# Score products of 64 rows on both halves of the array, in a transformer block on one Trainium2 core

## The chip, the cores and the metric

The kernel runs on one core of one Trainium2 chip, as one program. The metric is the device time of that program in microseconds. Three runs of the kernel before took 1164.08, 1166.16 and 1169.51 us; the median is 1166.16 us.

## The reference

Four batches of 4096 image positions and 128 text rows of width 256 go through a tokenizer, attention with 64 landmarks (16 heads of 16) and a routed FFN of eight experts.

```python
theta = jnp.linspace(0.0, 2.0 * jnp.pi, 16)             # tokenizer: two numbers per position
re = jnp.cos(delta_path / 2); im = jnp.sin(delta_path / 2) * jnp.sin(2 * chi_path)
acc = jnp.prod(re + 1j * im, axis=-1)
h = jnp.concatenate([jnp.stack([acc.real, acc.imag], -1) @ kernel + bias, txt], axis=1)
q, k, v = heads(layernorm(h) @ Wqkv + bqkv); q = q * scale
q_l, k_l = mean of q, k over 64 groups of 66 rows
attn1 = softmax(q @ k_l.T); attn2 = softmax(q_l @ k_l.T); attn3 = softmax(q_l @ k.T)
out = attn1 @ (pinv(attn2, 6 iterations) @ (attn3 @ v))
h = h + out @ Wout + bout
h = h + routed_ffn(layernorm(h))                        # top 2 of 8 experts
```

Each image row of `h` is fixed by two numbers. After layernorm it is a combination of four fixed vectors, so all score products of an image row contract over a few coefficients and not over 256 columns.

## The kernel before

The coefficients of a batch's 4096 positions lie transposed in `coef_t` (bfloat16, 128 partitions), split into three bfloat16 parts so that products are accurate. `g1` holds the landmark keys folded with the weights (for attn1), `g3` the landmark queries (for attn3), each as 128 rows by 1024 columns: 16 heads of 64 landmarks. A score product is one matmul of 128 rows with 512 columns into one bank of PSUM (`ps`, eight banks).

For each batch there are four stages.

1. **Setup.** Coefficients are transposed, landmarks formed, `g3` and `g1` multiplied out (L1504), copied by ScalarE (L749), and split in parts by VectorE (L905 to L907).
2. **Landmark stage.** A list, `plan()` (from L361), sets the order of work for TensorE, VectorE and ScalarE alike. It mixes the iterations of the inverse (`pinv`, L1593, with copies L782 and L1099 to L1106) with the attn3 scores. The score work has two passes. In a unit, scores of a head couple against 512 or 1024 positions go to PSUM (L1526) and VectorE takes their maxima (L1056 over two banks, `wide`; L1066 over one, `single`). In a tile, the scores of 128 positions less the maxima go to PSUM (L1549), ScalarE takes exps (L762 one bank, L774 two banks) and `pv` sums them with the coefficients (L1580). The first half of the heads (units) comes in the first stage, together with the inverse; then, mixed, the first half's tiles with the second half's units and the rest of the inverse; last, the second half's tiles.
3. **Nine chunks.** Eight of 512 positions and one of 128 text rows. In a chunk k TensorE issues scores (L1716, two couples at a time into banks 2 and 3), the scores by rows of the next chunk (`row_scores`, L1687, banks 0 and 1), the values (L1733, L1737), and the projection of chunk k-2 (L1751, L1753, bank 6, four tiles of 128 rows in two pairs). ScalarE takes the exps (L817), and copies values (L823) and projected rows (L830). VectorE takes the row maxima (L1138), the reciprocals, normalises chunk k-1 (L1175), and copies the transposed maxima into `coef_t` (L1143), where the next chunk's scores wait for them. VectorE also does, between its steps in a chunk, work for the routed FFN or for the next batch's tokens (`own`).
4. **Tail.** The last projections. Between batch 2 and batch 3 the FFN runs (L1846 to L1890).

The engines run their own queues in the order written; an instruction waits for counts of semaphores. What matters here: `row_scores` waits for `s1m_used` (VectorE has read the row scores before, the banks being single); the first tile of each projected pair waits for `o_ready` (both groups normalised) and for `out_ready` (ScalarE has copied the pair before, bank 6 being single); scores of a chunk wait for `m1t_sb` (maxima copied).

## Time and profile before

| what | value |
|---|---|
| median of three runs | 1166.16 us |
| the profiled execution | 1166.95 us, span 1165.1 us |
| mean granted clock of TensorE | 0.975 |
| busy: TensorE, VectorE, ScalarE, GpSimd | 89%, 62%, 46%, 21% of the span |
| chain that ended last | TensorE 70%, VectorE 19%, ScalarE 5%, issue 4%, DMA 1% |

The span is the time from the first to the last instruction that the profiler saw; 1.85 us of the profiled time lie around it. The chain is followed back from the last instruction, at each step to what released it. Busy TensorE is not TensorE at its peak: matmuls are pipelined, and a record lasts longer than the distance to the next one's start. In a timeline a row with x2 covers two instructions, and the bracket holds the idle time of the engine before it and what ended it.

### The profile page before, as it was taken

What the parts mean: (1) busy time and instruction counts of PE and PEld (TensorE: products, weight loads), DVE (VectorE), ACT (ScalarE), POOL (GpSimd) and SP (SyncE); (2) the same over time, 40 slices, a digit from 0 to 9 for tenths busy, and PEclk for the clock granted to TensorE, in tenths of its full rate; (3) what the DMA queues carried; (4) which work ended last, traced back from release to release, by engine and by line L of the source; (5) the groups of instructions that cost most, each with busy time, mean ns of one, the idle gap of its engine ahead of it and who ended that gap; (6) DMA issues with size and microseconds to landing.
All of it is one profiled execution on the core that took longest, in us unless ns stands there. A gap on an engine that the chain in (4) does not pass through costs nothing.

```text
span 1165.1 us, 22638 instructions
## 1 busy us (share of the span) xinstructions
PE 1042.6 (89%) x9696; PEld 566.6 (49%) x9696; DVE 725.5 (62%) x1193; ACT 530.3 (46%) x919; POOL 247.2 (21%) x349
## 2 busy tenths in 40 slices
PE   3678998999888997998789989999999989998998
PEld 0456443445655433446465334455666655533445
DVE  7769635875596448774786368842323378627884
ACT  1043565554335554552345645544333323564453
POOL 6514000000550000002660004602445210002210
PEclk9989999999889999999799999999999989999999
DMA  8000000001200001003030003325666310002322
GB/s 335 5 1 2 3 1 1 37 38 56 82 2 2 2 1 37 37 37 120 1 92 2 1 1 113 134 83 168 198 219 203 132 33 2 2 1 65 117 100 78
DMA packets 27919, 74.10 MB, mean 64 GB/s; under 512 B 5285, under 2 KB 6569, under 8 KB 27562
## 3 DMA queue, kind: packets, MB, share of 16 engines
q1 hardware_dynamic: 19754, 48.52, 11.5%
q0 software_dynamic: 8064, 24.13, 6.5%
q8 instruction: 77, 1.26, 0.5%
q14 instruction: 24, 0.20, 0.1%
HBM read 36.45 MB, written 36.18 MB: 62 GB/s over the span
## 4 chain that ended last, share of the span: by engine, by line
PE 70%; DVE 19%; ACT 5%; issue 4%; DMA 1%; POOL 0%; SPq 0%; DVEq 0%; ACTq 0%
PE ps L1593 9%; PE ps L1753 9%; PE ps L1580 5%; PE ps L1549 5%; PE ps L1687 5%; PE ps L1526 4%; PE ps L1733 4%; PE ps L1861 4%; PE ps L1877 4%; PE ps L1737 4%; PE ps L1716 3%; DVE m3part L1056 3%; DVE m3part L1066 2%; DVE m L1138 2%; PE ps L1751 2%
## 5 line engine op out<-in xcount | busy, mean ns | idle before, releaser
L1138 DVE TENSOR_REDUCE m<-ps 128x16 bf16<-128x1024 f32 x132 | 160.8, 1218 | 80.1 <-PE ps L1687 79.9
L817 ACT ACTIVATE prob<-ps 128x512 f32<-128x512 f32 (+1 forms) x288 | 147.4, 560 | 116.4 <-PE ps L1716 99.0
L1593 PEld LDWEIGHTS ps<-arena 64*64 64x64 f32 x3840 | 122.6, 139 | 45.2 <-issue 23.3
L1593 PE MATMUL ps<-arena 64*64 64x64 f32 x3840 | 133.2, 225 | 11.6 <-ACT arena L752 6.5
L782 ACT ACTIVATE arena<-ps 128x512 f32<-128x512 f32 x96 | 57.0, 597 | 120.5 <-PE ps L1593 120.5
L1526 PE MATMUL ps<-coef_t,g 128*128 128x512 bf16 x256 | 88.5, 407 | 20.9 <-DVE m3part L1056 13.6
L1066 DVE TENSOR_REDUCE m3part<-ps 128x1 f32<-128x512 f32 x128 | 81.1, 684 | 36.4 <-PE ps L1526 36.4
L429 POOL TENSOR_TENSOR arena<-xb,sb_const 128x512 f32<-128x512 f32 x7 | 7.7, 1096 | 404.9 <-DMA xb<-x 404.6
L762 ACT ACTIVATE prob<-ps 128x512 f32<-128x512 f32 x128 | 72.2, 596 | 43.0 <-PE ps L1549 42.3
L1549 PE MATMUL ps<-g,coef_t 128*128 128x512 bf16 x264 | 85.0, 382 | 6.7 <-DVE g L1082 3.6
L877 ACT ACTIVATE prob<-ps 128x512 f32<-128x512 f32 x96 | 52.0, 595 | 79.6 <-PE ps L1861 79.6
L1716 PE MATMUL ps<-coef_t,g 128*128 128x512 bf16 (+1 forms) x288 | 85.9, 366 | 1.4
L1687 PE MATMUL ps<-g,coef_t 128*128 128x512 bf16 x256 | 77.0, 383 | 4.8 <-DVE m L1138 4.8
L823 ACT ACTIVATE u_sb<-ps 128x512 f32<-128x512 f32 (+1 forms) x72 | 40.6, 564 | 83.3 <-PE ps L1737 83.3
L1056 DVE TENSOR_REDUCE m3part<-ps 128x1 f32<-128x1024 f32 x64 | 74.8, 1216 | 2.8 <-PE ps L1526 2.5
L1733 PE MATMUL ps<-prob,z_bd 128*32 128x512 f32 (+1 forms) x576 | 74.0, 567 | 0.1
L1737 PE MATMUL ps<-prob,sb_const 128*32 128x512 f32 (+1 forms) x576 | 73.0, 557 | 0.0
L1753 PE MATMUL ps<-wo,o_even 128*128 128x256 f32 x272 | 70.3, 381 | 2.3 <-ACT out_sb L830 2.3
L774 ACT ACTIVATE prob<-ps 128x1024 f32<-128x1024 f32 x64 | 62.4, 1021 | 20.8 <-PE ps L1549 20.7
L693 POOL DMA_INDIRECT arena<-y_dram,arena x32 | 31.1, 971 | 176.8 <-DVE arena L1302 152.5
L1580 PE MATMUL ps<-prob,cf 128*32 128x512 f32 x512 | 68.2, 605 | 0.0
L1753 PE MATMUL ps<-wo,arena 128*128 128x256 f32 x256 | 66.6, 385 | 0.0
(289 smaller groups left out, 1617.3 us busy)
## 6 DMA issues: line engine op xcount, KB each, us to landing
out<-out_sb SPq DMA_DIRECT2D x32, 512.0 KB, 2.6
rows_dram<-o_even SPq DMA_DIRECT2D x12, 512.0 KB, 8.3
y_dram<-prob SPq DMA_DIRECT2D x12, 512.0 KB, 3.3
arena<-out SPq DMA_DIRECT2D x6, 512.0 KB, 5.3
ql_bd<-rows_dram SPq DMA_DIRECT2D x6, 512.0 KB, 5.3
kl_bd<-rows_dram SPq DMA_DIRECT2D x6, 512.0 KB, 5.0
arena<-out SPq DMA_DIRECT2D x8, 256.0 KB, 3.1
out<-arena SPq DMA_DIRECT2D x8, 256.0 KB, 2.0
```

Source lines behind the costliest of these rows:

```text
L817: act.activation(p1[:, g, pp, 0:w], ps[:, 2 + pp % 2, 0:w], ACT.Exp).then_inc(S["p1_ready"], 1)
L1056: ins = dve.tensor_reduce(m3part[:, u // 4, u % 4:u % 4 + 1], ps[:, bank:bank + 2, :].rearrange("p a c -> p (a c)"), AX.X, ALU.max)
L1138: dve.tensor_reduce(m1[:, j, :], ps[:, 0:2, :].rearrange("p a (h c) -> p (a h) c", c=LM), AX.X, ALU.max).then_inc(S["s1m_used"], 4 if text ...
L1526: return pe.matmul(ps[:, bank, :], g3[:, 128 * p:128 * p + 128], coef_t[:, 512 * k:512 * k + 512], start=True, stop=True)
L1549: ins = pe.matmul(ps[:, bank, :], coef_t[:, 128 * n:128 * n + 128], g3[:, 512 * i:512 * i + 512], start=True, stop=n < NT)
L1580: ins = pe.matmul(ps[32 * q:32 * q + 32, 5, :], cf[:, n, :], p3[:, n % 8, :], start=g == 0, stop=g == NT // 4 - 1 and q > 0, skip_group_ch ...
L1593: ins = pe.matmul(pinv_bank(i)[r, n, :], lhs[r, n, :], rhs[r, n, :], start=True, stop=True)
L1687: ins = pe.matmul(ps[:, i, :], coef_t[:, ds(512 * k + 128 * j, 128)], g1[:, 512 * i:512 * i + 512], start=True, stop=True)
L1716: ins = pe.matmul(o, g1[:, 128 * p:128 * p + 128], coef_t[:, ds(512 * k, w)], start=True, stop=not text)
L1733: pe.matmul(ps[32 * q:32 * q + 32, (4, 7)[g], 0:w], z_bd[:, 4 * g + q, :], p1[:, g, q, 0:w], start=True, stop=True)
L1737: ins = pe.matmul(ps[32 * q:32 * q + 32, 5, 0:w], sb_const[:, a:a + 32], p1[:, g, q, 0:w], start=g == 0, stop=g == 1, skip_group_check=True)
L1753: ins = pe.matmul(o, o_sb[par][:, g, 128 * j:128 * j + 128], wo[:, g, :], start=text and g == 0, stop=g == 1)
```

## The change

The coefficients lie twice in `coef_t`, in rows 0 to 63 and again in rows 64 to 127, and `g1` and `g3` are 128 rows by 512 columns: heads are dealt to the two halves. A score product has 64 rows, and the pairs of products (lower half, upper half) go to two banks. Row maxima are written into columns of the coefficient table, and the transposed table is copied back with all 128 rows. In the landmark stage units are 17 of two banks for either half of the heads (before: 17 of two banks and 33 of one), tiles come in pairs of positions for both halves with one exp of 1024 columns. Units of the second half have banks 3 and 4 alone, tiles of the first half banks 6 and 7 alone. The setup has two g products, copies and splits in place of four (or eight). In a chunk the order of TensorE and VectorE is written anew; ScalarE's is as before. Parts of the coefficients for the next batch move by one chunk, from 6 and 7 to 7 and 8.

```diff
@@ plan (units, tiles; v counts the second half's units)
-            first_part += [("max", 0), steps[9], ("single", 0), ("single", 1), ("shift", 0)]
+            first_part += [("max", 0), steps[9], ("unit", 1, 0), ("shift", 0)]
...
-            for n in range(TILES):
-                mixed.append(("tile", n))
-                if n % 4 == 1 and n >= 5:
-                    mixed.append(("pv", 0, n // 4 - 1))
+            for m in range(HALF_EXPS):
+                mixed.append(("tiles", 0, m))
+                if m % 2 == 0 and m >= 2:
+                    mixed.append(("pv", 0, m // 2 - 1))
@@ ScalarE, setup
-                    for r in (slice(0, 32), slice(64, 128)):
-                        ins = act.activation(g[r, 512 * half:512 * half + 512], ps[r, bank, :], ACT.Copy)
+                    act.activation(g[:, :], ps[:, bank, :], ACT.Copy).then_inc(S["g_first"], 1)
@@ VectorE, start
-            dve.tensor_copy(g1[32:64, :], con("negind")[32:64])
@@ VectorE, row_max and max_rows
-                dve.tensor_reduce(m1[:, j, :], ps[:, 0:2, :].rearrange("p a (h c) -> p (a h) c", c=LM), AX.X,
+                halves = tc[:, 4 * k + j, :].rearrange("p (a c) -> p a c", a=2)
+                dve.tensor_reduce(halves[:, :, MAXROW:MAXROW + 8], ps[:, 0:2, :].rearrange("p a (h c) -> p a h c", c=LM), AX.X,
                                   ALU.max).then_inc(S["s1m_used"], 4 if text else 1)
...
-                dve.tensor_copy(coef_t[MAXROW:MAXROW + H, ds(512 * k, w)], psb(0)[MAXROW:MAXROW + H, 0:w]).then_inc(
-                    S["m1t_sb"], 1)
+                dve.tensor_copy(coef_t[:, 512 * k:512 * k + w], psb(0)[:, 0:w]).then_inc(S["m1t_sb"], 1)
@@ TensorE, unit and tiles
+                        for e in range(2):
+                            r = half_rows(e)
+                            ins = pe.matmul(ps[:, bank + e, :], g3[r, half_cols(p)], coef_t[r, 512 * k:512 * k + 512],
+                                            start=True, stop=True)
...
+                def scores3(n, i, e, bank):
+                    r = half_rows(e)
+                    o = ps[:, bank + e, 256 * (n % 2):256 * (n % 2) + 256]
+                    ins = pe.matmul(o, coef_t[r, 128 * n:128 * n + 128], g3[r, 256 * i:256 * i + 256],
+                                    start=True, stop=n < NT)
@@ TensorE, row_scores
+                if k and j == 0:
+                    pe.wait_ge(S["m1t_sb"], C9 * b + k)
                 for i in range(2):
-                    ins = pe.matmul(ps[:, i, :], coef_t[:, ds(512 * k + 128 * j, 128)], g1[:, 512 * i:512 * i + 512],
+                    r = half_rows(i)
+                    ins = pe.matmul(ps[:, i, :], coef_t[r, 512 * k + 128 * j:512 * k + 128 * j + 128], g1[r, :],
                                     start=True, stop=True)
@@ TensorE, chunk
+            def chunk(b, k, par, w):
+                text, before = k == CH, k >= 2
+                def next_rows(j):
+                    if j == 0 and k + 2 == CH:
+                        text_row_scores(b)
+                    elif j == 0 and k + 2 < CH:
+                        row_scores(b, k + 2, 0)
+                    elif j and k + 1 < CH:
+                        row_scores(b, k + 1, j)
+                pe.wait_ge(S["m1t_sb"], C9 * b + k + 1)
+                scores(b, k, 0, (0, 1), w, text)
+                next_rows(1)
+                if k == 0:
+                    landmark_values(b, 1)
+                if before:
+                    project(b, k - 2, par, 0, (0, 1))
+                scores(b, k, 0, (2, 3), w, text)
+                next_rows(2)
+                if k == 0:
+                    mixed_values(b, 1)
+                if before:
+                    project(b, k - 2, par, 1, (0,))
+                scores(b, k, 1, (0, 1), w, text)
+                next_rows(3)
+                values(b, k, 0, w)
+                scores(b, k, 1, (2, 3), w, text)
+                if k < CH:
+                    max_rows(b, k + 1, 1 if k + 1 == CH else 4)
+                if before:
+                    project(b, k - 2, par, 1, (1,))
+                values(b, k, 1, w)
+                next_rows(0)
@@ VectorE, chunk
+                if k + 1 < CH:
+                    row_max(b, k + 1, 1, False)
                 if prev:
                     turn_denominators(b, k - 1, 512)
...
                     turn_reciprocals(b, k - 1, 1, 512)
                     normalise(b, k - 1, 0, 1 - par, 512)
-                if nxt:
-                    max_rows(b, k + 1, P if text_next else 512)
-                if between:
-                    between()
+                if k < CH:
+                    max_rows(b, k + 1, P if k + 1 == CH else 512)
+                if k + 2 <= CH:
+                    row_max(b, k + 2, 0, k + 2 == CH)
                 if prev:
                     normalise(b, k - 1, 1, 1 - par, 512)
+                between()
```

TensorE in chunk 2 of batch 0, before: L1716 are scores, L1687 row scores, L1751 and L1753 a projected tile.

```order
L1716 MATMUL ps<-coef_t,g1 128x512 [waits p1_ready,m1t_sb]
L1716 MATMUL ps<-coef_t,g1 128x512 [waits p1_ready]
L1687 MATMUL ps<-g1,coef_t 128x512 [waits s1m_used]
L1687 MATMUL ps<-g1,coef_t 128x512
L1751 MATMUL ps<-res_w,coef_t 128x256 [waits out_ready,o_ready]
L1753 MATMUL ps<-wo,arena 128x256 x2
L1716 MATMUL ps<-coef_t,g1 128x512 [waits p1_ready] x2
L1751 MATMUL ps<-res_w,coef_t 128x256
L1753 MATMUL ps<-wo,arena 128x256 x2
L1687 MATMUL ps<-g1,coef_t 128x512 [waits s1m_used]
```

The same chunk in the changed kernel (L1730 scores, L1698 row scores, L1765 and L1767 a tile), from the scores on:

```order
L1730 MATMUL ps<-coef_t,g1 128x512 [waits p1_ready,m1t_sb]
L1730 MATMUL ps<-coef_t,g1 128x512 [waits p1_ready]
L1698 MATMUL ps<-g1,coef_t 128x512 [waits s1m_used]
L1698 MATMUL ps<-g1,coef_t 128x512
L1765 MATMUL ps<-res_w,coef_t 128x256 [waits out_ready,o_ready]
L1767 MATMUL ps<-wo,o_even 128x256 x2
L1765 MATMUL ps<-res_w,coef_t 128x256
L1767 MATMUL ps<-wo,o_even 128x256 x2
L1730 MATMUL ps<-coef_t,g1 128x512 [waits p1_ready] x2
L1698 MATMUL ps<-g1,coef_t 128x512 [waits s1m_used]
L1698 MATMUL ps<-g1,coef_t 128x512
L1765 MATMUL ps<-res_w,coef_t 128x256 [waits out_ready,o_ready]
```

The first row scores of the next chunk have left for the end of the chunk before, the row scores that follow the first score pair are now the second ones, the second tile stands before the scores of couples 2 and 3, and the third tile stands before the second group's scores.

VectorE in a middle chunk, before: L1149, L1155 and L1163 turn the denominators, L1138 are row maxima, L1175 normalises, L1143 copies the maxima.

```order
L1149 STREAM_TRANSPOSE d_sb<-ps 128x512 [waits ud_pe]
L1138 TENSOR_REDUCE m1<-ps 128x16 [waits s1m_pe]
L1155 RECIPROCAL rd<-d_sb 128x64 [waits d_ready]
L1138 TENSOR_REDUCE m1<-ps 128x16 [waits s1m_pe] x2
L1163 STREAM_TRANSPOSE r_all<-rd 128x512 [waits rd_ready]
L1138 TENSOR_REDUCE m1<-ps 128x16 [waits s1m_pe]
L1163 STREAM_TRANSPOSE r_all<-rd 128x512
L1175 TENSOR_TENSOR arena<-r_all,u_sb 128x512 [waits out_ps,u_ready,rt_ready]
L1143 COPY coef_t<-ps 16x512 [waits m1t_ps]
L1175 TENSOR_TENSOR arena<-r_all,u_sb 128x512 [waits u_ready,rt_ready]
```

VectorE in a middle chunk of the changed kernel (L1153 row maxima, L1189 normalises, L1158 copies):

```order
L1153 TENSOR_REDUCE arena<-ps 128x2x8 [waits s1m_pe]
L1163 STREAM_TRANSPOSE d_sb<-ps 128x512 [waits ud_pe]
L1169 RECIPROCAL rd<-d_sb 128x64 [waits d_ready]
L1153 TENSOR_REDUCE arena<-ps 128x2x8 [waits s1m_pe]
L1177 STREAM_TRANSPOSE r_all<-rd 128x512 [waits rd_ready]
L1153 TENSOR_REDUCE arena<-ps 128x2x8 [waits s1m_pe]
L1177 STREAM_TRANSPOSE r_all<-rd 128x512
L1189 TENSOR_TENSOR arena<-r_all,u_sb 128x512 [waits out_ps,u_ready,rt_ready]
L1158 COPY coef_t<-ps 128x512 [waits m1t_ps]
L1153 TENSOR_REDUCE arena<-ps 128x2x8 [waits s1m_pe]
L1189 TENSOR_TENSOR arena<-r_all,u_sb 128x512 [waits u_ready,rt_ready]
```

The maximum of the next but one chunk's first row scores stands between the copy of the maxima and the second `normalise`, whose result the projection waits for; the routing work, before it until now, comes behind.

## Rows read from the trace of the kernel before

**Rows 1.** Windows, chunk 0 to chunk 8, four batches: length, busy times, clock, DMA.

```profile
183.02:276.22 93.20, 88.56 (x562) 40.56 (x562) 70.89 (x108) 49.69 (x91) 0.00 (x0) 1.00 0.08 31
424.55:525.59 101.04, 90.79 (x563) 41.24 (x563) 77.87 (x143) 49.68 (x91) 0.00 (x0) 0.98 0.09 34
673.29:768.60 95.31, 89.10 (x562) 40.33 (x562) 74.36 (x121) 49.69 (x91) 32.21 (x32) 1.00 0.22 80
1049.05:1146.86 97.81, 89.00 (x562) 40.33 (x562) 77.96 (x116) 49.69 (x91) 19.71 (x20) 1.00 0.26 89
```

**Rows 2.** Windows of batch 1: first, mixed and last landmark stage.

```profile
319.00:357.16 38.16, 33.18 (x595) 22.70 (x595) 34.19 (x41) 13.66 (x23) 16.63 (x37) 0.87 0.01 2
357.16:400.23 43.07, 40.20 (x554) 20.85 (x555) 25.10 (x40) 24.80 (x43) 0.00 (x0) 1.00 0.01 2
400.23:424.55 24.32, 24.32 (x156) 7.80 (x154) 6.99 (x11) 16.70 (x18) 0.00 (x0) 1.00 0.00 1
```

**Rows 3.** Timeline, chunk 4 of batch 3: start, us, engine, operation, wait.

```profile
1096.75 0.60 PE L1716 MATMUL ps<-coef_t,g 128*128 128x512 bf16 x2
...
1097.19 0.60 PE L1687 MATMUL ps<-g,coef_t 128*128 128x512 bf16 x2
...
1098.02 0.68 DVE L1175 TENSOR_TENSOR o_even<-r_all,u_sb 128x512 f32<-128x512 f32 x1
...
1098.76 0.28 PE L1751 MATMUL ps<-res_w,coef_t 128*128 128x256 bf16 x1 [0.97 <-DVE o_even L1175]
...
1098.88 1.03 PE L1753 MATMUL ps<-wo,o_even 128*128 128x256 f32 x4
...
1099.75 0.59 PE L1716 MATMUL ps<-coef_t,g 128*128 128x512 bf16 x2
...
1100.16 1.08 ACT L817 ACTIVATE prob<-ps 128x512 f32<-128x512 f32 x2 [1.35 <-PE ps L1716]
...
1101.36 0.60 ACT L830 ACTIVATE out_sb<-ps 128x512 f32<-128x512 f32 x1
...
1103.07 0.61 PE L1687 MATMUL ps<-g,coef_t 128*128 128x512 bf16 x2
...
1103.61 1.07 PE L1733 MATMUL ps<-prob,z_bd 128*32 128x512 f32 x8
...
1105.46 0.61 PE L1687 MATMUL ps<-g,coef_t 128*128 128x512 bf16 x2
...
1109.44 0.60 PE L1716 MATMUL ps<-coef_t,g 128*128 128x512 bf16 x2
```

**Rows 4.** The page's groups by line: row maxima, paired exps.

```profile
L1138 DVE TENSOR_REDUCE m<-ps 128x16 bf16<-128x1024 f32 x132 | 160.8, 1218 | 80.1 <-PE ps L1687 79.9
...
L774 ACT ACTIVATE prob<-ps 128x1024 f32<-128x1024 f32 x64 | 62.4, 1021 | 20.8 <-PE ps L1549 20.7
```

**Rows 5.** Groups by line in the FFN: its 64-row products.

```profile
L1861 PE MATMUL ps<-arena 64*128 64x256 f32 x384 | 54.2, 402 | 1.0 <-DVE arena L1318 1.0
```

**Rows 6.** Timeline, setup of batch 1.

```profile
313.63 4.81 ACT L749 ACTIVATE g<-ps 32x512 bf16<-32x512 f32 x8
...
315.96 1.15 PE L1512 MATMUL ps<-sb_const,arena 64*64 64x64 f32 x32
...
318.46 0.60 ACT L752 ACTIVATE arena<-ps 128x512 f32<-128x512 f32 x1
```

**Rows 7.** Timeline, TensorE, last landmark stage of batch 1.

```profile
412.40 1.03 PE L1549 MATMUL ps<-g,coef_t 128*128 128x512 bf16 x4
...
414.80 1.03 PE L1549 MATMUL ps<-g,coef_t 128*128 128x512 bf16 x4
```

**Rows 8.** Timeline, VectorE, before the first batch.

```profile
13.60 1.79 DVE L929 CAST g<-sb_const 32x1024 bf16<-32x1024 f32 x1
```

**Rows 9.** Timeline, TensorE, chunk 3 of batch 1.

```profile
463.12 0.28 PE L1751 MATMUL ps<-res_w,coef_t 128*128 128x256 bf16 x1 [3.69 <-DVE arena L1175]
...
463.24 1.60 PE L1753 MATMUL ps<-wo,arena 128*128 128x256 f32 x4
```

More of the change, by code:

```diff
@@ L107, in constants @@
         one[64:128, g, 2 * g + 1] = 1.0
-    neg = part("negind").reshape(P, H, LM)
-    for h in range(H):
-        neg[MAXROW + h, h, :] = -1.0
+    for h in range(8):
+        part("selM")[h, MAXROW + h] = 1.0
+        part("negM")[h, 64 * h:64 * h + 64] = -1.0
+    for half in (0, 64):
+        for rows in SECOND + THIRD:
+            part("part")[half + rows[0]:half + rows[-1] + 1, 0] = -1.0
+        for rows in THIRD:
+            part("part")[half + rows[0]:half + rows[-1] + 1, 1] = -1.0
     part("before")[:] = np.triu(np.ones((P, P), np.float32), 1)
@@ L1035, in setup_sequence @@
                 ins.then_inc(S["xbd_ready"], 1)
-                for i in range(4):
+                for i in range(2):
                     split_g(b, i)
@@ L1343, in between @@
                         work()
-                chunk(b, 0, 0, 512, False, True, lambda: between(0))
-                for k in range(1, CH):
-                    chunk(b, k, k % 2, 512, True, True, lambda: between(k))
-                chunk(b, CH, 0, P, True, False, lambda: between(CH))
+                for k in range(C9):
+                    chunk(b, k, k % 2, 512 if k < CH else P, lambda: between(k))
                 turn_denominators(b, CH, P)
@@ L1523, in text_unit, with unit @@
                     return ins
-                def unit(p, k, bank):
-                    return pe.matmul(ps[:, bank, :], g3[:, 128 * p:128 * p + 128], coef_t[:, 512 * k:512 * k + 512],
-                                     start=True, stop=True)
-                def wide(u):
-                    if u == 0:
-                        pe.wait_ge(S["g_ready"], 4 * b + 2)
-                    if u >= 2:
+                def unit(i, u):
+                    if i == 0 and u == 0:
+                        pe.wait_ge(S["g_ready"], 2 * b + 1)
+                    if i:
+                        pe.wait_ge(S["s3m_used"], UNITS * b + HALF_UNITS + u)
+                    elif u >= 2:
@@ L1570, in tiles @@
                     if m < NT // 2:
-                        ins = scores3(2 * m + 1, 1, bank + 1)
+                        for n in (2 * m, 2 * m + 1):
+                            for e in range(2):
+                                ins = scores3(n, i, e, bank)
+                    else:
+                        for e in range(2):
+                            ins = scores3(NT, i, e, bank)
                     ins.then_inc(S["s3_pe"], 1)
@@ L1715, in scores @@
                     o = ps[:, 2 + pp % 2, 0:w]
-                    ins = pe.matmul(o, g1[:, 128 * p:128 * p + 128], coef_t[:, ds(512 * k, w)], start=True, stop=not text)
+                    r = half_rows(p % 2)
+                    ins = pe.matmul(o, g1[r, half_cols(p)], coef_t[r, 512 * k:512 * k + w], start=True, stop=not text)
                     if text:
```

370 lines of the change are left out of this document (166 added, 204 removed), and 1 row of the table late.

## Prediction

> **What bounds the kernel now.** I read the stages first (busy time of each engine between the starts of the chunks), then one chunk in order of time, then the groups by line, and last the places where TensorE stood still. The first view says where the time is. From the start of chunk 0 to the start of chunk 8 the four batches take 93.20, 101.04, 95.31 and 97.81 us, and TensorE is busy for 88.6 to 90.8 of them [rows 1]. Before that come the landmark stages (batch 1: 38.16 us until the first score tile, 43.07 us until the second half's first tile, 24.32 us until chunk 0), where TensorE is busy for 33.18, 40.20 and 24.32 us [rows 2]. So TensorE bounds the chunks and the last two landmark stages; in the first, VectorE is the busier one (34.19).
>
> One chunk in order of time [rows 3] shows how it keeps that. A pair of score products takes 0.44 from its start to the next pair's (1096.75 to 1097.19). It waits at one place only: the first projected tile stands 0.97 us, because `normalise` (1098.02, 0.68) came behind VectorE's routing work. Chunk 4 to 5 takes 12.69 us (1096.75 to 1109.44). The written order keeps something between each producer and its consumer: the score pair of 1099.75 has its exps at 1100.16 (1.08), and the copy that frees bank 6 runs at 1101.36 (0.60); by then TensorE has another tile, a row pair and a score pair to do before the next tile needs that bank.
>
> **The change, part by part.**
>
> *Two halves side by side.* A 128-row pair costs 0.60 in the record, two streams of 0.21 and a tail. If the two 64-row products of a pair run beside each other, it costs one stream less, 0.39. That they do is shown by the FFN's 64-row products of 256 columns: 384 of them keep the engine busy for 54.2 us, 0.14 each at a mean record of 402 ns [rows 5], while four 128-row products of as many columns take 1.03 (1098.88), 0.26 each. A chunk has four row pairs and four score pairs, so 8 x 0.21 = 1.7 us of streaming goes. What comes back is the change of shape between these products and the projected tiles, the values and the transposes. One such change can be read in [rows 3]: the row pair at 1103.07 is followed by the values at 1103.61, 0.54 where 0.44 is the plain pitch, so 0.10 to 0.11. Four changes of shape per chunk become nine: +0.5 us. I take -1.2 us a chunk for streaming.
>
> The row shows 0.10 for one change. The Trainium skill says (TensorEngine Tiling (Array Packing), Key Properties) that going from one tiling mode to another, unlike going to another tile, drains the engine. It gives no price; if the drain cost a whole tail (0.39 less 0.21, so 0.18) at each change, five more changes would make +0.9 instead of +0.5, some 12 us over 32 chunks, which lies inside the range below.
>
> *The order in a chunk.* This is the large term. I follow chunk k from the moment T = 0 at which TensorE starts the row pair of chunk k+1 (now the last thing in the chunk before), with durations of [rows 3, 4] and 0.05 from one engine's end to the other's start (`normalise` ends at 1098.70, the tile starts at 1098.76).
> - VectorE's row maximum of that pair (1.22) runs 0.44 to 1.66. The row banks are single, so the next row pair, now second in the chunk behind one score pair of 0.44, can't start before 1.72. Before, a tile and a score pair stood between two row pairs. Wait: 0.9 to 1.3 us.
> - `normalise` of the other group is behind that maximum (now issued after it): 1.68 to 2.36. Tiles 0 and 1 of chunk k-2 wait for it until 2.42: another 0.3. They take 0.97 each (1098.76 to 1099.75 is 0.99, with the start after a wait in it), until 4.35.
> - Scores of couples 2 and 3 at 4.45; exps 4.9 to 6.0; the copy of tiles 0 and 1 is queued on ScalarE behind these two exps, as before, and ends at 6.6. TensorE has only one row pair (0.2) before tile 2, which needs bank 6: it starts at 6.66, after a wait of 1.7 us. In the old order tile 1, a row pair and a score pair stood there.
> - Tile 2 to 7.62, scores, row pair, values (1.85 each, 1103.61 to 1105.46) to 10.0, u copy to 10.7, scores 10.1, their exps behind the u copy to 11.85; transposes and tile 3 to 11.63, second values 11.9 to 13.65. Next T = 0 at 13.74.
>
> So a middle chunk takes 13.7 us: 9.2 of streaming, 1 of changes of shape, some 3.3 of waits. Before it is 12.69 where VectorE has routing work, and less where it has little (batch 0: 93.20 for eight, 11.65 each). In return, VectorE's own work, up to about 2 us a chunk, finds room in it, so all batches come to the same length: chunk 0 10.8 and chunk 1 11.8 (no tiles yet), five of 13.74, chunk 7 14.9 (the text row pair and its maximum ahead of tiles 0 and 1): 106.2 us from chunk 0 to chunk 8. In batch 1 the 3.69 us wait for the entry places [rows 9] is only partly covered: +2.4. The short chunk 8 has the same waits: +2.2. Against [rows 1] that is +15.2, +9.8, +13.1 and +10.6: **+48.7 us**. The cost is nothing only if the waits weren't there; ends: +25 (waits of 1.7 and 0.3 go, the single row banks stay) and +60 (changes of shape at 0.2, pairs at 0.44).
>
> The copy of the row maxima into the coefficients goes from 16 to 128 rows of the same 512 columns. No row of before shows that copy; I price it at nothing extra, with the 0.68 of a 128 x 512 operation on VectorE (1098.02) as the upper end; it lies beside tile 3 and the second values.
>
> *Setup of a batch.* ScalarE's eight g copies (4.81) become two of 0.6; the copy at 318.46 that starts the inverse then waits only for the product of 315.96 (1.15): 318.46 becomes 317.2. The g products stream six quarters instead of eight, so 315.96 may come 0.55 earlier, when VectorE's factor is there [rows 6]. -1.85 each batch, **-7.4**. Four splits become two on VectorE, beside this.
>
> *First stage.* VectorE bounds it and its maxima stay 17 of 1.22 [rows 4]; shorter are the shift (half the transposed width, some 0.6) and part of 17 x 0.21 on TensorE. I take -1.5 (between 0 and -4), **-6**.
>
> *Mixed stage.* TensorE is busy 40.2 of 43.07 [rows 2]. 64 streams of 0.21 become 32: -6.7; changes of shape between scores, inverse and weighted sums +2. But tiles and units are now on one buffer each: a tile pair goes round in 0.4 + 0.05 + 1.02 + 0.05 = 1.5 [rows 4], a unit in 0.4 + 1.22 + 0.1 = 1.7, and several follow each other with nothing of the inverse between. I take -2.2, **-8.8** in all. Ends: 0 and -7 a batch.
>
> *Last stage.* Two tile pairs go round in 2.40 (412.40 to 414.80 [rows 7]) with TensorE full; now ScalarE's two exps of 1.021 [rows 4] are the longer: about 2.05. Eight times 0.35: -2.9, **-11.6** (ends -5 and -14).
>
> This is where a second rule speaks against the change: the chain of maxima and exps that empties PSUM is as long as before. The Trainium skill (TensorEngine Tiling (Array Packing), PSUM Bottleneck) says that tiling speeds up TensorE but not the emptying of PSUM. If that held everywhere in the landmark stages, the last three terms would be near the small ends (0, 0 and -5 in all), a result some 21 us above mine; [rows 2] show VectorE and ScalarE busy only 25 of 43 us in the mixed stage, so I don't take it.
>
> *Start.* One cast of 1.79 on the way to the first landmarks goes [rows 8]: **-1.6**.
>
> **Sum.** -7.4 - 6 - 8.8 - 11.6 - 1.6 = -35.4, against +48.7: +13.3. The profiled execution took 1166.95 us (span 1165.1 and 1.85 around it), 0.8 above the median of 1166.16; on the median scale this is 1179.5. **Forecast: 1180 us.**
>
> **Rivals.**
> 1. *Faster: the landmark stages give all that TensorE loses.* The mixed stage comes down to TensorE's own 36 us (-7), the first by 4 and the last by 3.5: with setup and start -67, and chunks at the small end, +40 by shorter waits: 1139; with my chunks 1148. For it: 40.2 of 43.07 busy. Against: the single buffers. It decides if the mixed stage falls under 39 us. Chance 0.22.
> 2. *No change.* Chunks at 13.3 (tile 2's wait a third smaller as the exps come earlier) and the mixed stage at 40: 1180 - 11 - 3 = 1166. Chance 0.16.
> 3. *The clock falls in the waits.* After the 3.69 us wait the next four products took 1.60 [rows 9] where those of 1098.88 take 1.03 [rows 3]; the granted clock of that stage was 0.98, and 0.87 in the first landmark stage, where TensorE stands still more often [rows 1, 2]. If the 1.7 us wait did it in half of the 32 chunks, at some 1.5 us each: +24, 1204. Against: the 0.97 us waits of batch 3 left the clock at 1.00 [rows 1]. Chance 0.14.
> 4. *The halves don't run side by side.* The pair stays 0.60: 8 x 0.21 a chunk, two thirds of it not covered by a wait, +36, and no gain in mixed and last: 1230. Against: [rows 5]. Chance 0.06.
>
> The forecast itself, 1170 to 1192, has 0.42. A measurement can tell about 0.5%, 5.8 us, from no change. Faster: rival 1 and a little of the forecast's edge, 0.23; same: rival 2 and the forecast's lower edge, 0.18; slower 0.59. Range for 8 in 10: from 1148, rival 1 with my chunks, to 1204, rival 3.
>
> **What would show it.** In the profile after: middle chunks 13 to 14.5 us apart in every batch, all batches alike; the first group of projected tiles waiting for `normalise` and the third tile waiting for ScalarE's copy of tiles 0 and 1 with 1.3 to 1.8 us each time; the second row pair waiting for VectorE's maximum. Score pairs at 0.39. The mixed stage between 39 and 42 us, the last between 20 and 22. If chunks are under 12 us the walk is wrong; if the clock in them is under 0.97, rival 3 is at work.

## The result, and the profile after

Four runs of the changed kernel took 1209.71, 1211.14, 1212.07 and 1215.26 us, median 1211.61; four of the kernel before 1165.99 in the median. The ratio is 1.0391, with a 95% interval of 1.0356 to 1.0426. (Ratios here are of the runs in the faster of two states that such a program shows; medians are of all runs.) The direction is the forecast one; the size is not. 1180 was forecast, 1204 was the upper end of the range.

First the same windows of the profile after as [rows 1] show of before (chunk 0 to chunk 8 in the four batches; window, length, then busy time of TensorE, weight loads, VectorE, ScalarE, GpSimd, then granted clock, DMA share, GB/s).

```profile
180.66:289.07 108.41, 83.64 (x564) 34.19 (x564) 67.98 (x101) 48.48 (x91) 0.00 (x0) 0.97 0.07 27
438.60:547.76 109.16, 82.67 (x564) 34.30 (x564) 74.88 (x136) 48.49 (x91) 0.00 (x0) 0.98 0.08 32
694.71:801.45 106.74, 82.44 (x564) 34.24 (x564) 71.43 (x114) 48.48 (x91) 32.05 (x32) 0.98 0.20 72
1080.44:1188.79 108.35, 83.52 (x564) 34.45 (x564) 76.24 (x116) 48.50 (x91) 18.89 (x20) 0.97 0.23 81
```

93.20, 101.04, 95.31 and 97.81 us [rows 1] became 108.41, 109.16, 106.74 and 108.35: all batches alike, as forecast, and with TensorE busy for 82 to 84 us where it was busy for 89 to 91. From the first score of chunk 0 to the last score of chunk 8 the four batches take 54.8 us more. The forecast had 48.7.

Then the stages of batch 1 ahead of its chunks: setup (from the last score of the batch before to the first product of the inverse), first landmark stage, mixed stage up to the second shift, and the rest up to chunk 0. The first fence is the kernel before, cut at the same places, the second the changed one.

```profile
282.44:319.11 36.67, 30.05 (x237) 21.68 (x234) 15.57 (x34) 11.17 (x24) 15.84 (x24) 0.91 0.24 81
319.11:357.16 38.05, 33.18 (x595) 22.70 (x595) 34.08 (x41) 13.57 (x22) 16.63 (x37) 0.87 0.01 2
357.16:395.75 38.59, 36.19 (x531) 19.20 (x532) 24.42 (x39) 21.96 (x38) 0.00 (x0) 1.00 0.01 2
395.75:424.55 28.80, 28.33 (x178) 9.45 (x177) 7.67 (x12) 19.54 (x24) 0.00 (x0) 1.00 0.00 1
```

```profile
297.72:336.84 39.12, 34.12 (x252) 24.01 (x251) 15.44 (x33) 7.58 (x17) 15.85 (x24) 0.76 0.22 76
336.84:372.09 35.25, 28.64 (x595) 22.04 (x596) 29.34 (x34) 13.57 (x22) 16.58 (x37) 0.87 0.01 2
372.09:412.95 40.86, 32.58 (x574) 19.00 (x575) 23.76 (x24) 22.45 (x26) 0.00 (x0) 0.96 0.01 2
412.95:438.60 25.65, 23.73 (x210) 8.77 (x208) 8.65 (x13) 17.49 (x19) 0.00 (x0) 1.00 0.00 1
```

Setup 36.67 to 39.12, first stage 38.05 to 35.25, mixed 38.59 to 40.86, rest 28.80 to 25.65. Over the four batches: setup and start +4.0, first stage -10.3, mixed +8.3, rest -12.6; together -10.6 where -35.4 was forecast. With +54.8 that is +44.2, the growth of the span (1165.1 to 1209.3). The mixed stage and the rest don't hold quite the same work in the two kernels: one weighted sum of 8 products and three of the first half's 33 tiles stand ahead of the second shift after the change and behind it before, so the two stages together are what compares. The forecast cut them at the second half's first tile (the weighted sum differs there too); there batch 1 goes from 43.07 to 44.73 and from 24.32 to 21.78 [rows 2], and the four batches come to +5.8 and -10.2.

One middle chunk of the changed kernel, in order of time (TensorE, VectorE, ScalarE; the bracket is the idle time ahead and what ended it):

```profile
233.27 0.39 PE L1698 MATMUL ps<-g,coef_t 64*128 64x512 bf16 x2
...
233.49 0.38 PE L1730 MATMUL ps<-coef_t,g 64*128 64x512 bf16 x2
...
233.70 1.23 DVE L1153 TENSOR_REDUCE arena<-ps 128x16 bf16<-128x1024 f32 x1 [2.87 <-PE ps L1698]
...
234.98 0.39 PE L1698 MATMUL ps<-g,coef_t 64*128 64x512 bf16 x2 [1.11 <-DVE arena L1153]
...
235.58 0.28 PE L1765 MATMUL ps<-res_w,coef_t 128*128 128x256 bf16 x1 [0.21 <-DVE o_even L1189]
...
238.06 1.08 ACT L835 ACTIVATE prob<-ps 128x512 f32<-128x512 f32 x2 [2.52 <-PE ps L1730]
...
239.03 0.60 ACT L848 ACTIVATE out_sb<-ps 128x512 f32<-128x512 f32 x1
...
239.78 0.27 PE L1765 MATMUL ps<-res_w,coef_t 128*128 128x256 bf16 x1 [1.54 <-ACT out_sb L848]
...
246.86 0.39 PE L1698 MATMUL ps<-g,coef_t 64*128 64x512 bf16 x2
```

From one first row pair to the next it takes 13.59 us (233.27 to 246.86). Each wait of the forecast's walk is there: the second row pair 1.11 us behind VectorE's maximum, the first tile 0.21 behind `normalise`, the third tile 1.54 behind ScalarE's copy of tiles 0 and 1, which stands behind the exps of couples 2 and 3. A pair of 64-row products has a pitch, from its start to the next one's, of 0.22 (233.27 to 233.49) where [rows 3] show 0.44.

In the chain that ended last TensorE fell from 70% to 61% and ScalarE rose from 5% to 12%; VectorE's unit maxima now lead it:

```profile
PE 61%; DVE 19%; ACT 12%; issue 6%; DMA 2%; POOL 0%; SPq 0%; DVEq 0%; ACTq 0%
DVE m3part L1080 8%; PE ps L1767 7%; PE ps L1604 6%; PE ps L1747 6%; PE ps L1751 5%; PE ps L1591 4%; ACT prob L835 4%; PE ps L1868 4%; PE ps L1884 3%; ACT prob L793 3%; PE ps L1564 3%; PE ps L1557 2%; PE ps L1730 2%; DVE arena L1153 2%; PE ps L1698 2%
```

### The profile page after: what moved, and what is told of

It reads as the page before. It is cut to its first block, busy times and chain, and to the rows that moved or that the text cites. A ratio compares the mean times of both kernels' runs of the same rounds, so it can differ in the third digit from the quotient of the medians.

```text
span 1209.3 us, 23222 instructions
## 1 busy us (share of the span) xinstructions
PE 987.6 (82%) x10056; PEld 542.1 (45%) x10056; DVE 699.0 (58%) x1113; ACT 505.2 (42%) x831; POOL 245.5 (20%) x349
## 4 chain that ended last, share of the span: by engine, by line
PE 61%; DVE 19%; ACT 12%; issue 6%; DMA 2%; POOL 0%; SPq 0%; DVEq 0%; ACTq 0%
DVE m3part L1080 8%; PE ps L1767 7%; PE ps L1604 6%; PE ps L1747 6%; PE ps L1751 5%; PE ps L1591 4%; ACT prob L835 4%; PE ps L1868 4%; PE ps L1884 3%; ACT prob L793 3%; PE ps L1564 3%; PE ps L1557 2%; PE ps L1730 2%; DVE arena L1153 2%; PE ps L1698 2%
## 5 line engine op out<-in xcount | busy, mean ns | idle before, releaser
L1153 DVE TENSOR_REDUCE arena<-ps 128x16 bf16<-128x1024 f32 x132 | 160.3, 1215 | 120.2 <-PE ps L1698 101.1
L1080 DVE TENSOR_REDUCE m3part<-ps 128x2 f32<-128x1024 f32 x128 | 152.8, 1220 | 52.3 <-PE ps L1557 52.2
L793 ACT ACTIVATE prob<-ps 128x1024 f32<-128x1024 f32 x128 | 126.6, 1024 | 72.6 <-PE ps L1564 72.5
L1698 PE MATMUL ps<-g,coef_t 64*128 64x512 bf16 x256 | 50.4, 391 | 47.3 <-DVE arena L1153 46.7
L895 ACT ACTIVATE prob<-ps 128x512 f32<-128x512 f32 x96 | 52.0, 595 | 80.7 <-PE ps L1868 80.7
L1747 PE MATMUL ps<-prob,z_bd 128*32 128x512 f32 (+1 forms) x576 | 75.9, 601 | 10.3 <-ACT prob L835 8.9
L1557 PE MATMUL ps<-coef_t,g 64*128 64x512 bf16 x256 | 50.5, 413 | 37.8 <-DVE m3part L1080 36.3
L1765 PE MATMUL ps<-res_w,coef_t 128*128 128x256 bf16 x128 | 35.0, 274 | 48.4 <-ACT out_sb L848 37.7
L1751 PE MATMUL ps<-prob,sb_const 128*32 128x512 f32 (+1 forms) x576 | 73.1, 581 | 0.0
L1767 PE MATMUL ps<-wo,o_even 128*128 128x256 f32 x272 | 69.4, 381 | 2.3 <-ACT out_sb L848 2.3
L1564 PE MATMUL ps<-g,coef_t 64*128 64x256 bf16 x528 | 52.8, 277 | 21.5 <-ACT prob L793 17.3
L1767 PE MATMUL ps<-wo,arena 128*128 128x256 f32 x256 | 64.7, 380 | 0.0
L1698 PEld LDWEIGHTS ps<-g,coef_t 64*128 64x128 bf16 x256 | 12.4, 94 | 101.8 <-DVE arena L1153 78.2
L1730 PE MATMUL ps<-coef_t,g 64*128 64x512 bf16 (+1 forms) x288 | 57.7, 368 | 0.0
```

The costliest lines, as they stand in the source:

```text
L793: act.activation(p3[:, a:a + 2, :].rearrange("p n (e c) -> p e n c", e=2), ps[:, bank:bank + 2, :].rearrange("p e (n c) -> p e n c", n=2), ...
L1080: ins = dve.tensor_reduce(m3part[:, p:p + 2, u % CH], ps[:, bank:bank + 2, :], AX.X, ALU.max)
L1153: dve.tensor_reduce(halves[:, :, MAXROW:MAXROW + 8], ps[:, 0:2, :].rearrange("p a (h c) -> p a h c", c=LM), AX.X, ALU.max).then_inc(S["s1m ...
L1564: ins = pe.matmul(o, coef_t[r, 128 * n:128 * n + 128], g3[r, 256 * i:256 * i + 256], start=True, stop=n < NT)
L1698: ins = pe.matmul(ps[:, i, :], coef_t[r, 512 * k + 128 * j:512 * k + 128 * j + 128], g1[r, :], start=True, stop=True)
L1730: ins = pe.matmul(o, g1[r, half_cols(p)], coef_t[r, 512 * k:512 * k + w], start=True, stop=not text)
```

## The experiments

Each is the changed kernel with one thing undone or moved, unless it says otherwise. The line numbers in their profiles differ by a few. Where no ratio is given an experiment is a single run. Ten runs of one of these kernels (the one with order and buffers undone) lie between 1149.46 and 1167.63 us, so a total alone says little below some 10 us; stages at one granted clock say more.

**The chunk order as it was.** TensorE and VectorE in a chunk have the order of before; 64-row products stay, and so do the landmark stages, but for one row pair that goes back from their last step into chunk 0.

```diff
                 scores(b, k, 0, (0, 1), w, text)
-                next_rows(1)
...
+                    row_scores(b, k + 1, 0)
...
-                    project(b, k - 2, par, 0, (0, 1))
+                    project(b, k - 2, par, 0, (0,))
                 scores(b, k, 0, (2, 3), w, text)
...
+                    project(b, k - 2, par, 0, (1,))
...
+                    row_scores(b, k + 1, 1)
...
```

> The changed kernel with the order of TensorE and VectorE in a chunk as it was before the change (row scores of the next chunk behind the chunk's first score pair, tiles spread 1-1-1-1, row maximum behind the turned denominators). Products of 64 rows and everything else stay. Theory A (the chunks grew by waits that the new order makes): a middle chunk without routing work falls from 13.59 us to about 10.7 (10.4 to 11.6), chunk 0 to chunk 8 from 108.4 to 87-92, the whole kernel to about 1140 us. Rival B (they grew by the changes of shape and by 64-row products that cost more than half): the middle chunk stays at 12.5 or more, the kernel at 1180 or more.

It took 1155.41 us, 11.9 less than the kernel before beside it (1167.31). One of its middle chunks without routing work, from its first scores to the next chunk's:

```profile
249.31:260.32 11.01, 10.74 (x76) 4.49 (x73) 8.70 (x11) 6.51 (x12) 0.00 (x0) 1.00 0.12 48
```

11.01 us: theory A holds for the chunk, rival B doesn't. The changed order alone costs 2.58 us a chunk (13.59 less 11.01). And the halves side by side alone are worth little: 11.01 against 11.54 in such a chunk of before (252.66 to 264.20), with TensorE still busy for 10.74. The kernel ended at 1155 and not at 1140 because chunks 0 and 1 of two batches ran at a granted clock of 0.76 and 0.85 (14.05 and 11.4 us; 11.29 and 9.8 at 1.00), and because chunks with routing work stayed at 12.1.

**Tile 2 behind the next score pair.**

```diff
+                scores(b, k, 1, (0, 1), w, text)
                 if before:
                     project(b, k - 2, par, 1, (0,))
-                scores(b, k, 1, (0, 1), w, text)
                 next_rows(3)
```

> The changed kernel with one step moved: tile 2 behind the next score pair instead of ahead of it. Theory A: tile 2 still waits for the copy on ScalarE, but the score pair runs in that wait; a middle chunk falls by about 0.5 us, from 13.59 to 13.1, the kernel to about 1199 us. Rival (that wait isn't on the path that sets the chunk's length): 13.5 or more, no change.

1200.16 us. The tile's wait (TensorE's and ScalarE's rows of chunk 2, batch 0):

```profile
217.37 0.39 PE L1698 MATMUL ps<-g,coef_t 64*128 64x512 bf16 x2
...
222.16 1.08 ACT L835 ACTIVATE prob<-ps 128x512 f32<-128x512 f32 x2 [2.52 <-PE ps L1730]
...
222.81 0.88 PE L1730 MATMUL ps<-coef_t,g 64*128 64x512 bf16 x2
...
223.13 0.60 ACT L848 ACTIVATE out_sb<-ps 128x512 f32<-128x512 f32 x1
...
223.88 0.27 PE L1765 MATMUL ps<-res_w,coef_t 128*128 128x256 bf16 x1 [0.19 <-ACT out_sb L848]
```

The wait of 1.54 us is now 0.19, but the middle chunk only fell from 13.59 to 13.37. Tile 2 starts 6.51 us behind the first row pair in both (217.37 to 223.88 here, 233.27 to 239.78 above): ScalarE's copy sets that moment, and what is saved is the 0.22 of the score pair that now stands in the wait. The chunk lies between the two expectations, nearer to the rival. The total met theory A's 1199, but not by its half microsecond a chunk: with the last chunks, which gain more, the chunks give 2.2 to 2.6 us a batch, 9.7 in all.

**Row pairs and tiles apart.**

```diff
                 scores(b, k, 0, (0, 1), w, text)
-                next_rows(1)
...
                 if before:
                     project(b, k - 2, par, 0, (0, 1))
+                next_rows(1)
                 scores(b, k, 0, (2, 3), w, text)
@@ VectorE (the second row maximum also moves, behind the turned denominators)
...
-                if k + 2 <= CH:
-                    row_max(b, k + 2, 0, k + 2 == CH)
                 if prev:
                     normalise(b, k - 1, 1, 1 - par, 512)
+                if k + 2 <= CH:
+                    row_max(b, k + 2, 0, k + 2 == CH)
```

> The changed kernel with the row pairs spread: the second row pair behind tiles 0 and 1 instead of ahead of them, and VectorE's second normalise ahead of the next row maximum. Theory A: the waits at the second row pair and at tile 0 (1.1 and 0.2 us) go; a middle chunk falls to about 12.1 us, the kernel to about 1173. Rival (the time comes back as a longer wait at tile 2 or at the values): 13.3 or more.

1209.87 us, and yet the step works. A chunk of batch 0 without routing work, then two neighbours of batch 3 with it:

```profile
209.06:221.09 12.03, 10.60 (x75) 4.48 (x72) 9.48 (x14) 6.41 (x12) 0.00 (x0) 1.00 0.06 24
...
1119.53:1132.19 12.66, 10.64 (x74) 4.55 (x72) 10.24 (x15) 6.41 (x12) 3.78 (x4) 1.00 0.36 125
1132.19:1146.31 14.12, 12.08 (x75) 5.02 (x72) 10.37 (x15) 6.41 (x12) 3.78 (x4) 0.88 0.32 113
```

12.03 us where 12.1 was expected, at a granted clock of 1.00. The last two do the same work; at 1.00 it takes 12.66, at 0.88 14.12, so the clock costs 1.5 us there. In this run such chunks, chunk 0 at 0.76 to 0.77 in every batch (14.4 to 14.8 us against 10.87) and chunk 1 at 0.59 in batch 3, gave back what the order gained. So the total says nothing about the step; chunks at one clock do.

**Double buffers in the mixed stage.** Units of the second half are single products in banks 3 and 4 in turn, tiles are one half of two tiles in banks 6 and 7 in turn; the steps come in the order of before.

```diff
-                    bank = 3 if i else PAIR_BANKS[u % 2]
+                    bank = 3 + u % 2 if i else PAIR_BANKS[u % 2]
...
-                        pe.wait_ge(S["s3m_used"], UNITS * b + HALF_UNITS + u)
+                        pe.wait_ge(S["s3m_used"], UNITS * b + HALF_UNITS + max(u - 1, 0))
```

> The changed kernel with the mixed landmark stage in steps of one bank, double-buffered, in the step order of before the change: second-half units are single 64-row products in banks 3 and 4 in turn (33 maxima of 512 columns), first-half tiles are one half of two tiles in banks 6 and 7 in turn (exps of 512 columns). Theory C (the mixed stage lost its gain to the single buffers): it falls from 44.4 us (batch 1) to 39-41, the kernel by about 14 us to 1197. Rival D (it lost it to the clock after the first tiles and to changes of shape): 43.5 us or more, the kernel within 4 us of 1211.

1214.73 us, no gain in the total. The mixed stage of batches 1 and 3, and the rest of batch 3:

```profile
370.49:409.05 38.56, 33.87 (x561) 20.11 (x561) 24.71 (x39) 22.48 (x39) 0.00 (x0) 0.96 0.01 2
...
1020.72:1057.25 36.53, 32.49 (x561) 19.27 (x561) 24.62 (x39) 21.13 (x38) 0.00 (x0) 1.00 0.01 2
1057.25:1084.04 26.79, 25.38 (x223) 9.17 (x222) 8.64 (x13) 19.25 (x24) 0.00 (x0) 1.00 0.00 1
```

The mixed stage fell by 2.1 to 2.9 us in every batch (38.04, 38.56, 38.69, 36.53), and the rest grew by 1.1 (26.79 against 25.65), since one weighted sum and three tiles fall into it again, as before the change. At the expectation's cut batch 1 fell from 44.73 to 43.23 us: theory C's 39 to 41 is out, and rival D comes near (43.5 or more; the total within 4 us of 1211). What the buffers are worth shows only with the clock beside each length. In the changed kernel and the runs that leave this stage alone, the stage is 38.04 to 38.09 at a granted clock of 1.00, 39.45 to 40.86 at 0.96 and 40.16 to 41.71 at 0.92; with double buffers it is 36.53 at 1.00 and 38.04 to 38.69 at 0.96. That is 1.5 us less at 1.00, but 1.1 of it comes back in the rest, with the work that moved: mixed stage and rest together are 63.74 with single buffers (38.09 and 25.65) and 63.32 with double ones (36.53 and 26.79), so single buffers cost about 0.4 us a batch, as far as one batch of this run shows. A clock of 0.96 costs 1.4 to 2.8, of 0.92 2.1 to 3.6. (The granted clock is either 1.00, 2.4 GHz, or 0.50, 1.2 GHz; a window's value is the mean.) Before, it is 1.00 in all four batches. Two rows for the single buffers, from other runs here, batch 3 of the run with tile 2 moved and batch 1 of the run with the row pairs apart:

```profile
1008.25:1046.34 38.09, 31.23 (x574) 18.17 (x574) 23.74 (x24) 21.17 (x25) 0.00 (x0) 1.00 0.01 3
```

```profile
366.87:408.58 41.71, 33.64 (x574) 19.15 (x575) 23.75 (x24) 22.43 (x26) 0.00 (x0) 0.92 0.01 2
```

**Without the products of 8 rows in the setup.** This leaves out the subtraction of the maxima in the chunks' scores.

```diff
-                    for e in range(2):
-                        pe.matmul(ps[half_rows(e), 2, a:a + 256], con("selM")[0:8, :], con("negM")[0:8, a:a + 256],
-                                  start=True, stop=False)
```

> The changed kernel without the four products of 8 rows that put the rows of -1 for the maxima into g1 (so the maxima aren't subtracted in the chunks' scores). Theory E (the setup lost its gain because g1's products, 4.2 us at half clock, now stand on TensorE ahead of the product that starts the inverse): the time from g3's products to the inverse falls by 1.0 to 2.1 us in each batch, the kernel by 4 to 8 us. Rival F (VectorE's factor sets that start, as the prediction had it): the inverse starts as late as before, no change.

1199.87 us. From g3's first product to the product that starts the inverse it took 3.92, 3.93, 4.36 and 3.92 us, where the changed kernel and all runs that leave this alone take 6.11 in each batch: 1.8 to 2.2 less. Theory E, not F. The whole setup fell by 3.5, 4.9, 2.1 and 4.0 us; what goes beyond these 2 us can't be put down to the step, since the mean granted clock of the setup differs as well (batch 1 has 0.76, here 0.90), as it does between runs that leave the setup alone (batch 1 has 0.84 and 37.28 us with double buffers).

**The same products moved into a wait.** They come ahead of the wait for the landmark queries, and g1 is summed in bank 5.

```diff
+                for e in range(2):
+                    pe.matmul(ps[half_rows(e), 5, :], con("selM")[0:8, :], con("negM")[0:8, :], start=True, stop=False)
                 pe.wait_ge(S["qlbd_ready"], b + 1)
...
```

> The changed kernel with the products of 8 rows for the maxima moved ahead of TensorE's wait for the landmark queries (1.6 us idle), into bank 5, where g1 is then summed. Theory E: what the run without them gained stays for the larger part, 1 to 2 us a batch in the setup; the kernel 4 to 8 us under 1211. Rival (they delay the queries' own products by as much): no change.

1204.22 us; setup 3.3, 2.7, 3.0 and 2.1 shorter, and from g3's first product to the inverse 3.92, 3.93, 4.21 and 3.93 us. Batch 2 of the changed kernel, then of this run:

```profile
584.31 1.98 PE L1511 MATMUL ps<-ql_bd,mt 128*64 128x256 f32 x8
...
586.22 1.12 PE L1518 MATMUL ps<-sb_const 8*64 8x256 f32 x4
...
587.27 1.12 PE L1521 MATMUL ps<-kl_bd,mt 128*64 128x256 f32 x4
...
587.49 0.69 DVE L1058 TENSOR_TENSOR arena<-s,s2m 128x512 f32<-128x512 f32 x1
...
588.32 1.12 PE L1518 MATMUL ps<-sb_const 8*64 8x256 f32 x4
...
589.37 1.12 PE L1521 MATMUL ps<-kl_bd,mt 128*64 128x256 f32 x4
...
590.42 1.97 PE L1530 MATMUL ps<-sb_const,arena 64*64 64x64 f32 x32
```

```profile
575.31 1.07 PE L1503 MATMUL ps<-sb_const 8*64 8x512 f32 x4
...
579.96 1.98 PE L1513 MATMUL ps<-ql_bd,mt 128*64 128x256 f32 x8
...
581.72 1.92 PE L1520 MATMUL ps<-kl_bd,mt 128*64 128x256 f32 x8
...
583.14 0.97 DVE L1058 TENSOR_TENSOR arena<-s,s2m 128x512 f32<-128x512 f32 x1
...
584.17 1.28 PE L1529 MATMUL ps<-sb_const,arena 64*64 64x64 f32 x32 [0.52 <-DVE arena L1058]
```

In the changed kernel the four groups of g1's products (1.05 each, at a granted clock of 0.50) run from 586.22 to 590.42; VectorE's factor is ready at 588.18, and the product that starts the inverse comes 2.24 later, behind them. Moved, that product waits for the factor alone (0.52), which is what the forecast had taken for granted. g3 to inverse is 6.11 us in the first fence (584.31 to 590.42) and 4.21 in the second.

**An early exp table.** One exp of a single column on ScalarE ahead of its wait for the first tile.

```diff
+                if i == 0 and m == 0:
+                    act.activation(warm[:, :], halfpi[:, :], ACT.Exp)
```

> The changed kernel with one exp of a single column on ScalarE ahead of its wait for the first tile, so that the load of the exp table (1.28 us) lies in ScalarE's idle time and not between the first tile and its exp. Theory G (the clock fell in the mixed stage because TensorE, with single buffers, stands 2.24 us behind that load): the granted clock of the mixed stage is 1.00 in all batches, the stage 36.7 to 38.1 us instead of 39.5 to 40.9, the kernel 10 to 14 us under 1211. Rival (the clock falls at that place anyway, 0.92 to 0.96): only the 1.3 us go, 39 to 40 us, the kernel about 5 us lower.

1214.09 us. The clock was 0.92, 1.00, 0.92 and 0.96, the stage 40.16, 38.09, 40.22 and 39.54. TensorE's wait of 2.24 us at the second tile pair is down to 0.96, and in three batches the clock falls all the same. Theory G fell, and even at 1.00 the stage is no shorter than without (38.09 in both): the table load wasn't on the path. The batch with 1.00 shows that the clock can stay up there; what decides it is open.

**Order and buffers undone together.**

> Both undone at once: chunk order as before the change, and the mixed stage in double-buffered steps of one bank; products of 64 rows stay. If the two effects are separate they add up: chunks as in the run with the old chunk order (middle chunk 11.0 without routing work), mixed stage 38.0 to 38.7, together some 5 us under that run: 1147 to 1155 us, faster than the kernel before by 1 to 1.6%. Rival (low clock takes it back): 1155 to 1165.

1156.2 us in the median of ten runs, ratio to before 0.991 (0.9881 to 0.9939): 0.9% less, clear of the noise but too little to call it faster. It lies just outside the expected span and inside the rival's, and it is no better than the order alone, in line with the small gain of the buffers.

**And VectorE's own work last.** The one step of the new VectorE order that the forecast said gives something back, added to that run.

```diff
-                between()
                 if prev:
                     normalise(b, k - 1, 1, 1 - par, 512)
+                between()
```

> As the run that undoes both, and VectorE's routing work behind the second normalise instead of ahead of it (the one step of the new VectorE order that the prediction said gives something back). Theory A: chunks with routing work fall from 12.1 to 11.2-11.5 us, the others stay at 11.0; 1140 to 1148 us. Rival (the work then delays the next chunk's denominators and first row maximum by as much): chunks with work stay at 12 or more, no difference to the run without this step.

1136.64 us, ratio 0.9727 (0.968 to 0.9775): faster, and below the expected 1140. Chunks of batch 3, with routing work in each, fell from 12.12 to 11.17, just under the 11.2 of theory A; without work they stay at 11.01. `normalise` no longer stands behind the work, and the next chunk isn't later by it.

**All of it, with early table and early products.**

> The run with old chunk order, double buffers and the routing work last (1136.6 us), with the early table and the early products added. If the parts add up: mixed stage 36 to 37.5 us, setup 1 to 2 us a batch shorter: 1118 to 1130 us. Rival (the clock falls elsewhere instead): 1133 to 1140.

1123.92 us, ratio 0.9631 (0.961 to 0.9651): faster than both kernels, within the expected span, although the mixed stage (39.43, 38.02, 39.18, 39.27 at 0.91 to 0.96) gave nothing. Setup did: with the start it is 316.5 us in the profile, against 326.5 without these two parts.

## Why the prediction was wrong

Of the 31 us by which the growth was too small, 6 are the chunks, 13 the setup with the start and 15 the mixed stage; the last stage adds 1, and the first gave 4 more than forecast.

**The order in a chunk: right, in part by luck.** +48.7 forecast, +54.8 measured. A middle chunk 13.74 forecast and 13.59 measured, chunk 0 10.8 and 10.87, batch 1's chunk with the entry places +2.4 and +2.37 (15.96 against 13.59), chunk 8 longer by 2.2 and 2.4. The waits of the walk are there with 1.11, 0.21 and 1.54 us. But two terms in it were off and cancel: the halves alone brought 0.53 us a chunk (11.54 to 11.01) where 1.2 was forecast, and the order cost 2.58 where the walk has some 3.3 of waits. The difference of 6 us is chunk 1, 13.1 to 14.7 us where 11.8 was forecast, and chunk 0 of batch 0 (12.39): the granted clock there is 0.77 to 0.87. Chunk 1 of batch 1, then the same steps in a middle chunk of batch 0 (from 227.48, at 1.00) and in that chunk 1 (from 455.03):

```profile
449.47:462.63 13.16, 8.14 (x54) 1.87 (x52) 8.65 (x12) 5.32 (x10) 0.00 (x0) 0.87 0.00 0
```

```profile
227.48 0.38 PE L1698 MATMUL ps<-g,coef_t 64*128 64x512 bf16 x2
...
227.79 1.07 PE L1747 MATMUL ps<-prob,z_bd 128*32 128x512 f32 x8
...
229.65 0.39 PE L1730 MATMUL ps<-coef_t,g 64*128 64x512 bf16 x2
...
455.03 0.61 PE L1698 MATMUL ps<-g,coef_t 64*128 64x512 bf16 x2 [1.68 <-DVE arena L1153]
...
458.78 0.39 PE L1730 MATMUL ps<-coef_t,g 64*128 64x512 bf16 x2
```

From the last row pair over the values to the next scores it takes 2.17 us at 1.00 and 3.75 in chunk 1, where the clock is 0.50 in between. Without these 1.58 us chunk 1 of batch 1 would be 11.6 (an estimate), as forecast.

**First and last stage: right.** -10.3 for -6 (within its ends, 0 and -16), -10.2 for -11.6.

**The mixed stage failed, by 15 us: +5.8 for -8.8 at the forecast's cut.** The step was "a tile pair goes round in 1.5, a unit in 1.7 [...] I take -2.2", a sum that has the clock at 1.00 throughout. Both loop times are right (374.94 to 376.45 is 1.51, 380.33 to 382.05 is 1.72). The clock was not: 0.92 to 0.96 in all four batches, where it is 1.00 before. At 1.00 the mixed stage and the rest take 63.74 us together, 255.0 in four batches; measured are 263.8, so by this estimate some 9 of the 15 us are the clock. Rival 3 had a fall of the clock, but in the middle chunks. At 1.00 the two stages would have come to -13 against before, where -20.4 was forecast for them, so 7 us are missing at full clock too. What the trace shows for them is waits: a unit waits 1.1 to 1.3 us for the maximum of the unit before, wherever at most a tile pair stands between the two:

```profile
374.94 0.39 PE L1564 MATMUL ps<-g,coef_t 64*128 64x256 bf16 x4 [2.24 <-ACT prob L793]
...
382.05 0.39 PE L1557 MATMUL ps<-coef_t,g 64*128 64x512 bf16 x2 [1.11 <-DVE m3part L1080]
...
386.38 0.39 PE L1557 MATMUL ps<-coef_t,g 64*128 64x512 bf16 x2 [1.32 <-DVE m3part L1080]
```

At a clock of 1.00 the stage is 36.53 with double buffers and 37.88 to 38.59 before, with the same work ahead of the second shift. So halving 64 streams to 32 brings 1.4 to 2.1 us a batch and not 6.7; TensorE is busy for only 32.49 of the 36.53. I argued that VectorE and ScalarE were busy for only 25 of 43 us; busy share says nothing of a chain that goes from one engine to the next. That the chain of inverse, maxima and exps now holds the stage is read from the waits; no run takes it apart. It is what the rule said that I set aside (the Trainium skill, TensorEngine Tiling (Array Packing), PSUM Bottleneck: the matmuls get faster, the emptying of PSUM doesn't). The trace agrees with it in this stage alone: first, mixed and last stage would have come to about -5 by it, and they came to -14.7 with the clock's loss in them.

**The setup failed, by 13 us: +4.0 for -9.0, the start with it.** The step was "the g products stream six quarters instead of eight, so 315.96 may come 0.55 earlier, when VectorE's factor is there". I counted columns and took VectorE's factor as what ends last. It isn't: it is ready 2.24 us before the inverse starts, in all four batches. The six quarters run at a granted clock of 0.50 in every batch and take 6.11 us; before, it is 4.57 to 4.95 from g3's first product to the inverse in three batches, where the clock is 1.00 from g1 on, and 6.22 in batch 3, where it is 0.67 there. At 1.00 the six would take some 3.1 (an estimate, half of 6.11), and the factor, 3.87 us behind g3's first product, would end last as forecast. At 0.50 g1 alone takes 4.2, half of it the products of 8 rows, which write in every batch the rows of -1 that the cast of [rows 8] wrote once, and all of it stands ahead of the inverse on TensorE's queue. Why the clock is 0.50 there is open. In the eight runs with these products in that place, setup and start come to between +0.6 and +5.6 against before, with them left out or moved to -10.5, -7.0 and -8.7 (the run with all of it), around the forecast.

**Rivals.** The clock rival was right that the clock costs and wrong in the place: it put the loss at the 1.7 us waits of the middle chunks, and these stay at 1.00 in all four batches. The loss is in chunk 1, the mixed stage and the setup. The other three are out: the landmark stages don't give all that TensorE loses (-10.6 with setup and start, the mixed stage above 39 us), the halves run side by side (a pitch of 0.22), and of the two parts of "no change" neither came (chunks of 13.3, the mixed stage at 40).

## What to carry to other kernels

Making an engine's work shorter moves the bound only where that engine is what the next step waits for: here it brought 0.5 us of 11.5 in a chunk and 1.4 to 2.1 of 38 in the mixed stage (with double buffers), and a new order that put each consumer right behind its producer cost 2.6 us a chunk. Where a shorter operation frees a slot, put other work into that slot (VectorE's own work behind the last step that others wait for brought 0.95 us a chunk), and price every instruction that stands in the queue ahead of the one that starts a chain. Where stages are cut at a step of the list, see that both sides hold the same work. Compare stages at one granted clock before you trust a total: here the same chunk took 12.66 or 14.12 us.

## What the hardware showed that was not expected

- The kernels with 64-row products ran at a lower mean granted clock: 0.935 to 0.949 in the four runs of the changed one and 0.933 in the run with the old chunk order, where TensorE waits less, against 0.960 to 0.978 in the runs of before. It fell in chunk 1, where TensorE has no tiles and waits three times 1.1 to 1.7 us, and after the first tiles of the mixed stage; the waits of 1.11 and 1.54 us in middle chunks left it at 1.00 in the changed kernel, and in the run with the row pairs apart it fell in some of them. No run here settles what decides. The same chunk of the same kernel is at 0.76 in one batch and at 1.00 in the next (chunk 0 with the old order, batches 1 and 2: 14.05 and 11.29 us).
- Changes of shape cost little: a row pair followed by values has a pitch of 0.31 us (227.48 to 227.79 in the profile after) where pair to pair is 0.22, so 0.09.
- The copy of the maxima, from 16 to 128 rows of 512 columns, kept its 0.42 us.
- Products of 8 rows with 256 columns cost as much as those of 128 rows: 1.05 us from one group of four to the next, for either (586.22, 587.27, 588.32, at a granted clock of 0.50).
